# Last mixture-of-experts layer: token lists in place of a scatter, output rows written slot by slot, one block

### Which function is being tuned?

```python
def _expert_ffn(x, w1, w2, w3):
    h = jax.nn.gelu(x @ w2 * (x @ w1), approximate=False)
    return h @ w3
...
vals, idx = jax.lax.top_k(logits, TOPK)                 # TOPK = 2
scores = jax.nn.softmax(vals, axis=-1)
mask3 = onehot * (pos < capacity)
token_mask = mask3.sum(-1).reshape(b, t, TOPK)
assign = jnp.einsum('tke,e->tk', mask3, jnp.arange(E)).astype(jnp.int32)
i_max = assign.reshape(b, t, TOPK).max(axis=-1)
for i in range(E):
    y = jnp.where((i_max == i)[..., None], _expert_ffn(x, W1[i], W2[i], W3[i]), y)
expert_outputs = jnp.where(token_mask[..., None] > 0, y[:, :, None, :], x[:, :, None, :])
out = jnp.einsum('btkD,btk->btD', expert_outputs, scores)
...
x = x + _L1_ffn_ref(_layernorm(x)[None], ...)[0]
```

### What was edited?

The scatter and its buffer go. VectorE builds, by comparisons, and TensorE, by 16 small matmuls, a table with the token numbers of each slot; empty places in a slot repeat its first token. The normed tokens are stored to DRAM as they are made, and GpSimd gathers each slot's tokens from there by the table. Experts without tokens get no slot, and the loop no longer computes ahead past the last slot. VectorE makes a base row for each token (the residual plus the second coefficient times the normed row, and the first coefficient in a 513th column), which SyncE stores to DRAM. For each slot GpSimd gathers the base rows, VectorE adds the coefficient times the down matmul's sums, straight from PSUM, and GpSimd scatters the result to the rows of the output. So GpSimd issues three indirect transfers for each slot, each after a copy of a column of the table; the buffers for the slot's tokens, base rows and output rows are single. ScalarE's copy out of PSUM, SyncE's stores, the last gather and the additions of the third block are gone, and all of it is in one block. The mask of the routing is computed in fewer operations.

```diff
--- before.py
+++ after.py
@@ -30,7 +30,7 @@
     H1 = e1_w1.shape[2]
     HK1 = H1 // P
     SLOTS0 = 2 * T // P + E + 1
-    SLOTS1 = T // P + E + 1
+    SLOTS1 = T // P + E - 1
     NOH = 4
     EPS = 1e-5
     BIG = 1e30
@@ -64,8 +64,8 @@
...
         slots0_y = dram("slots0_y", [SLOTS0 * P, D])
-        slots1_x = dram("slots1_x", [SLOTS1 * P, D])
-        slots1_y = dram("slots1_y", [SLOTS1 * P, D])
+        zeros_d = dram("zeros", [P, D])
+        base_d = dram("base_rows", [T, D + 1])
         X = sb("X", [P, NT, D])
@@ -75,12 +75,12 @@
         U = sb("U", [P, (2 * UPP + DOWNP) * PIECE + SPARE])
...
-        def scatter(pool, r, slots, choices, rows):
-
-            pool.wait_ge(r.dest_ready, 1)
-            for k in range(choices):
-                for i in range(NT):
-                    nc.gpsimd.indirect_dma_start(slots, bass.IndirectOffsetOnAxis(dest_i[:, k, i:i + 1], 0),
-                                                 rows[:, i, :], None).then_inc(r.scattered, 16)
-            pool.wait_ge(r.scattered, 16 * NT * choices)
-
...
@@ -622,6 +618,9 @@
                 sp.wait_ge(out1_done, NT)
                 for e in range(5, E):
                     load_mix(e)
+                for i in range(NT):
+                    sp.wait_ge(base_ready, i + 1)
+                    sp.dma_start(base_d[i * P:(i + 1) * P, :], BASE[:, i, :]).then_inc(base_out, 16)
...
-                scatter(pool, r1, slots1_x, 1, XN)
...
+                for i in range(NT):
+                    pool.wait_ge(r1.normed, i + 1)
+                    pool.dma_start(xn_d[i * P:(i + 1) * P, :], XN[:, i, :]).then_inc(xn_out, 16)
+                pool.wait_ge(xn_out, 32 * NT)
+                def tokens1(j):
+                    nc.gpsimd.tensor_copy(x_idx, slot1_tok[:, ds(j, 1)]).then_inc(x_here, 1)
+                    pool.wait_ge(x_here, j + 1)
+                    pool.sem_inc(all_stored, 1)
+                    nc.gpsimd.indirect_dma_start(x1_slot, None, xn_d, bass.IndirectOffsetOnAxis(x_idx, 0)).then_inc(x1_in, 16)
+                def rows1(j):
+                    nc.gpsimd.tensor_copy(base_idx, slot1_tok[:, ds(j, 1)]).then_inc(base_here, 1)
+                    pool.wait_ge(base_here, j + 1)
+                    pool.sem_inc(all_stored, 1)
+                    nc.gpsimd.indirect_dma_start(base_slot, None, base_d, bass.IndirectOffsetOnAxis(base_idx, 0)
+                                                 ).then_inc(base_in, 16)
+                def sums1(j):
+                    pool.wait_ge(y1_sb, j + 2)
+                    nc.gpsimd.tensor_copy(out_idx, slot1_tok[:, ds(j, 1)]).then_inc(out_here, 1)
+                    pool.wait_ge(out_here, j + 1)
+                    pool.sem_inc(all_stored, 1)
+                    nc.gpsimd.indirect_dma_start(out, bass.IndirectOffsetOnAxis(out_idx, 0), out_slot, None
+                                                 ).then_inc(out_stored, 16)
+                pool.wait_ge(lists_ready, 2)
+                tokens1(0)
+                for j in (1, 2):
+                    pool.wait_ge(x1tr_ps, j)
+                    tokens1(j)
+                pool.wait_ge(base_out, 16 * NT)
+                rows1(0)
+                pool.wait_ge(r1.dest_ready, 1)
+                total1 = pool.value_load(rtab1[0:1, 2 * E:2 * E + 1], min_val=T // P, max_val=SLOTS1)
+                final1 = pool.value_load(rtab1[0:1, 1:2], min_val=T // P - 1, max_val=SLOTS1 - 1)
+                known = pool.value_load(rtab1[0:1, 2:3], min_val=T // P - 3, max_val=SLOTS1 - 3)
+                with pool.Fori(0, known) as j:
+                    pool.wait_ge(x1tr_ps, j + 3)
+                    tokens1(j + 3)
+                    sums1(j)
+                    rows1(j + 1)
+                with pool.Fori(known, final1) as j:
+                    sums1(j)
+                    rows1(j + 1)
+                sums1(final1)
+                pool.wait_ge(out_stored, total1 * 16)
+                pool.sem_inc(all_stored, 1)
...
+                flags = nexp[:, 0:2, :].rearrange("p (k a) e -> p k a e", a=1).broadcast_to([P, 2, NT, E])
+                hits = region(8704 + 3 * NT * E, 2, NT * E).rearrange("p k (i e) -> p k i e", e=E)
+                hots = region(8704 + NT * E, 2, NT * E).rearrange("p k (i e) -> p k i e", e=E)
+                own(nc.vector.tensor_scalar(dest[:, :, :], sm[:, 0:2, :], -1.0, float(E), ALU.mult, ALU.add))
+                dve.wait_ge(r1.pairs_ps, 1)
+                own(nc.vector.tensor_scalar(nexp[:, 0:2, :], PS[:, 5, 0:2 * E].rearrange("p (a e) -> p a e", a=2), float(T), None,
+                                            ALU.is_ge))
+                own(nc.vector.tensor_tensor(hits, hots, flags, ALU.mult))
+                own(nc.vector.tensor_reduce(kept, hits, AX, ALU.add))
+                own(nc.vector.tensor_tensor(kept, kept, over_tiles(last_tok[:, :], P, 2, NT), ALU.mult))
+                own(nc.vector.tensor_scalar(kept, kept, -1.0, 1.0, ALU.mult, ALU.add))
+                own(nc.vector.tensor_tensor(dest[:, :, :], dest[:, :, :], kept, ALU.mult))
+                own(nc.vector.tensor_tensor(sm[:, 0, :], dest[:, 0, :], dest[:, 1, :], ALU.max))
+                nc.vector.tensor_tensor(oh_b[:, :, :], e_idx[:, :, :], spread(sm[:, 0, :], P, NT, E),
+                                        ALU.is_equal).then_inc(r1.mask_ready, 1)
...
+                dve.wait_ge(r1.pos_ps, 1)
+                own(nc.vector.scalar_tensor_tensor(cmp8[:, :, :], spread(PS[:, 1, 0:E], P, E, 8), float(P), k128[:, :, :], ALU.add,
+                                                   ALU.is_gt))
+                own(nc.vector.tensor_reduce(nexp[:, 0, :], cmp8[:, :, :], AX, ALU.add))
+                own(nc.vector.tensor_tensor(cmp8[:, :, :], before[:, :, :], over_tiles(nexp[:, 0, :], P, E, E), ALU.mult))
+                own(nc.vector.tensor_reduce(nexp[:, 1, :], cmp8[:, :, :], AX, ALU.add))
+                own(nc.vector.tensor_scalar(nexp[:, 2, :], nexp[:, 1, :], float(P), None, ALU.mult))
+                own(nc.vector.tensor_tensor(rt[:, 4], PS[:, 0, 0:NT * E].rearrange("p (i e) -> p i e", i=NT),
+                                            over_tiles(nexp[:, 2, :], P, NT, E), ALU.add))
+                own(nc.vector.tensor_tensor(rt[:, 3], rt[:, 4], oh_b[:, :, :], ALU.mult))
+                own(nc.vector.tensor_reduce(dest[:, 0, :], rt[:, 3], AX, ALU.add))
+                dve.wait_ge(ranks_ready, 3)
+                own(nc.vector.tensor_tensor(slot1_ge, spread(dest[:, 0, :], P, NT, SLOTS1), over_tiles(slot1_lo, P, NT, SLOTS1),
+                                            ALU.is_ge))
+                own(nc.vector.tensor_reduce(slot1_of, slot1_ge, AX, ALU.add))
+                nc.vector.tensor_tensor(slot1_hot, spread(slot1_of, P, NT, SLOTS1), over_tiles(slot1_no, P, NT, SLOTS1),
+                                        ALU.is_equal)
+                own(nc.vector.tensor_scalar(place1_in, slot1_of, -float(P), float(P + 1), ALU.mult, ALU.add))
+                own(nc.vector.tensor_tensor(place1_in, place1_in, dest[:, 0, :], ALU.add))
+                own(nc.vector.scalar_tensor_tensor(first_in, place1_in, 1.0, tok1, ALU.is_equal, ALU.mult))
+                nc.vector.tensor_tensor(slot1_first, slot1_hot, spread(first_in, P, NT, SLOTS1), ALU.mult)
+                for i in range(NT):
+                    last = nc.vector.tensor_scalar(place1_hot[:, i, :], rank1_up, place1_in[:, i:i + 1], tok1[:, i:i + 1],
+                                                   ALU.is_equal, ALU.mult)
+                last.then_inc(list_hots, 1)
+                own(nc.vector.tensor_tensor(nexp[0:1, 2, 0:1], nexp[0:1, 0, E - 1:E], nexp[0:1, 1, E - 1:E], ALU.add))
+                nc.vector.tensor_scalar(rtab1[0:1, 0:1], nexp[0:1, 2, 0:1], -2.0, None, ALU.add)
+                nc.vector.tensor_scalar(rtab1[0:1, 1:2], nexp[0:1, 2, 0:1], -1.0, None, ALU.add)
+                nc.vector.tensor_scalar(rtab1[0:1, 2:3], nexp[0:1, 2, 0:1], -3.0, None, ALU.add)
+                nc.vector.tensor_copy(rtab1[0:1, 2 * E:2 * E + 1], nexp[0:1, 2, 0:1])
+                own(nc.vector.tensor_tensor(slot_cmp[0:1, :, :], over_tiles(nexp[0:1, 1, :], 1, SLOTS1 + 1, E),
+                                            slot_idx[0:1, :, :], ALU.is_le))
+                own(nc.vector.tensor_reduce(slot_row[0:1, :], slot_cmp[0:1, :, :], AX, ALU.add))
+                nc.vector.tensor_scalar(expert_of[0:1, :], slot_row[0:1, :], -1.0, None, ALU.add).then_inc(r1.dest_ready, 1)
+                dve.wait_ge(list_ps, 2)
+                own(nc.vector.tensor_scalar(list_f, PS[:, 5, 64:64 + SLOTS1], 0.0, None, ALU.is_equal))
+                own(nc.vector.tensor_tensor(list_f, list_f, PS[:, 5, 80:80 + SLOTS1], ALU.mult))
+                nc.vector.scalar_tensor_tensor(slot1_tok, list_f, -1.0, PS[:, 5, 64:64 + SLOTS1], ALU.add,
+                                               ALU.add).then_inc(lists_ready, 1)
...
```

(200 more changed lines are left out.)

91 lines of the change are left out of this document (removed).

### What does the profiler show before the change?

One profiled execution on the slowest core, in us unless ns is written; L12 is line 12 of the kernel. 1 busy time (PEld: TensorE's weight loads), 2 busy tenths in 40 slices (PEclk: granted clock), 3 DMA queues, 4 the chain that ended last, 5 costly groups with the idle time before them and its releaser, 6 DMA issues. The chain is left out here.

```text
span 1144.5 us, 29954 instructions
## 1 busy us (share of the span) xinstructions
PE 998.5 (87%) x11880; PEld 775.0 (68%) x11881; DVE 644.6 (56%) x1287; ACT 392.7 (34%) x640; POOL 89.8 (8%) x135
## 2 busy tenths in 40 slices
PE   4799895898899999998999999999999499719990
PEld 2244443887889999987988999999998144504440
DVE  6998677998883376588422211248423475613334
ACT  1243334667752263575211111135313421201110
POOL 2000010010000000000000000000000400030003
PEclk9799997899989999998999999999999699859995
DMA  8331153499983066489300000024620480432225
GB/s 285 137 145 38 38 215 111 160 350 347 351 323 122 18 225 251 165 315 335 147 18 9 18 18 18 9 92 166 219 81 13 138 278 17 143 114 67 90 92 183
DMA packets 67680, 167.69 MB, mean 147 GB/s; under 512 B 5824, under 2 KB 18560, under 8 KB 67520
## 3 DMA queue, kind: packets, MB, share of 16 engines
q1 hardware_dynamic: 58688, 142.10, 34.5%
q0 software_dynamic: 6080, 19.93, 5.6%
q10 hardware_dynamic: 2880, 5.24, 1.2%
HBM read 143.40 MB, written 25.95 MB: 148 GB/s over the span
## 5 line engine op out<-in xcount | busy, mean ns | idle before, releaser
L1259 PE MATMUL PS<-R,U 128*128 128x128 f16 x9600 | 553.0, 221 | 21.2 <-DVE R L822 17.5
L1259 PEld LDWEIGHTS PS<-R,U 128*128 128x128 f16 x9600 | 548.8, 99 | 27.5 <-DVE R L822 18.4
L448 DVE SCALAR_TENSOR_TENSOR U<-U 128x1024 f16<-128x1024 f32 x192 | 222.2, 1217 | 47.8 <-ACT U L444 46.2
L444 ACT ACTIVATE U<-U 128x1024 f16<-128x1024 f32 x192 | 186.6, 1050 | 75.5 <-issue 67.6
L1259 PE MATMUL PS<-U,R 128*128 128x512 f16 x480 | 107.0, 379 | 0.0
L1539 ACT ACTIVATE R<-PS,R 128x128 f32<-128x128 f32 x160 | 44.5, 369 | 131.3 <-PE PS L1259 131.3
L822 DVE SCALAR_TENSOR_TENSOR R<-PS,R 128x512 f16<-128x512 f32 x20 | 13.8, 688 | 133.7 <-ACT R L1517 133.7
L1167 PE MATMUL PS<-U,R 128*128 x312 | 76.2, 406 | 13.2 <-DVE U L782 12.1
L1259 PEld LDWEIGHTS PS<-U,R 128*128 128x128 f16 x480 | 46.0, 98 | 52.2 <-DVE R L843 0.5
L782 DVE TENSOR_SCALAR U<-R 128x1024 f16 x156 | 74.7, 479 | 0.2
L1167 PEld LDWEIGHTS PS<-U,R 128*128 x312 | 32.2, 103 | 56.9 <-issue 26.5
(11 more groups left out here) (302 smaller groups left out, 794.1 us busy)
## 6 DMA issues: line engine op xcount, KB each, us to landing
U<-in_L_ffn_wv_dram SPq DMA_DIRECT2D x32, 1024.0 KB, 8.6
U<-in_L_ffn_w_dram SPq DMA_DIRECT2D x30, 1024.0 KB, 5.5
U<-in_L_ffn_wg_dram SPq DMA_DIRECT2D x28, 1024.0 KB, 7.4
U<-in_L_ffn_W_dram SPq DMA_DIRECT2D x24, 512.0 KB, 9.2
slots_y<-R ACTq DMA_DIRECT2D x20, 256.0 KB, 2.6
slots_x<-R SPq DMA_DIRECT2D x1, 4352.0 KB, 15.4
edge_counts<-R SPq DMA_DIRECT2D x16, 256.0 KB, 2.0
U<-in_L_ffn_wg_dram SPq DMA_DIRECT2D x2, 2048.0 KB, 15.3
```

Source lines behind the costliest of these rows:

```text
L444: nc.scalar.activation(half(block, 0, range(PIECE)), piece, ACT.Copy, scale=W_UP).then_inc(hi_done, 1)
L448: nc.vector.scalar_tensor_tensor(half(block, 1, range(PIECE)), piece, W_UP, half(block, 0, range(PIECE)), ALU.mult, ALU.subtract).then_inc ...
L1259: last = nc.tensor.matmul(out, left(a), right(b), start=(start and n == 0 and a + b == 0), stop=(stop and n == len(pairs) - 1 and a == 1))
```

### What were the times without the change?

| | |
|---|---|
| time, median of 3 runs (lowest to highest) | 1148.53 us (1147.56 to 1150.76) |
| the profiled execution's own time | 1146.15 us |
| its span in the trace | 1144.5 us |
| TensorE matmul busy | 998.5 us (87%) |
| TensorE weight load busy | 775.0 us (68%) |
| VectorE busy | 644.6 us (56%) |
| ScalarE busy | 392.7 us (34%) |
| GpSimd busy | 89.8 us (8%) |
| DMA, mean over the span | 147 GB/s |

### What was predicted before the run?

The prediction took GpSimd to replace TensorE as the loop's bound, at about 6.9 us a slot through single buffers. Hand-over, loop and end summed to 29 us off the span, less some contention: 1121 us, from 1108 to 1138.

### Faster or slower?

New time over old: 0.9913, so faster.

The changed kernel took 1138.96 us (median; 1136.87 to 1141.09), against 1148.67 us: a ratio of 0.9913, 95% interval 0.9889 to 0.9938. It is faster by 0.9%, where 2.4% was forecast. The profiled execution took 1138.18 us, its span is 1136.4 us.

A forecast was written before the change was run, and what follows sets the result against it.

The forecast's parts named there:

- That the time would fall: Whole kernel: faster by over 0.3% at chance 0.93, within 0.3% at 0.03, slower at 0.04.
- The empty expert's slot: Slot loop: expert 0 drops out, leaving 13 slots where 14 stores started before.
- The end, forecast at 4 us from the last sums: End of the kernel: one copy, one scatter and its landing, about 4 us, ending near 1115 us.
- the 20.7 us from the first scatter to TensorE's first transposes: Hand-over before the change, 1005.28 to 1025.94 us, ascribed to the scatter, the change of block and a load.
- The period, forecast at 6.9 us: Slot loop: chain through single buffers of sums issued 2.1, base rows copied 1.0, landed 2.9 to 3.6, VectorE 0.75 us.
- GpSimd replaces TensorE as the bound: Slot loop: TensorE set 5.85 us a slot before; GpSimd's three transfers take 6.4 us, the chain about 6.9.
- the dropped slot would about pay for the slower period: Slot loop: having 13 slots, not 14, was to about offset the longer time of each slot.
- The start, forecast near 1012 us of the trace: Hand-over: table at about 1007 us, first gather about 3.6 us to first use, TensorE begins near 1012; 14 us gained.
- the forecast end at 1115: Trace end: first sums near 1028 us, twelve periods to 1111, then about 4 us to near 1115.
- contention: Allowance for VectorE and GpSimd contending, taken off the 29 us gain in span; the prediction gave it no size.
- The larger time that it named as its risk: Slot loop: indirect transfers of about 3 us instead of 2.1 make the period above 9.5 us, time near 1152 us.

### Why the forecast had the direction right and missed the size

The measured gain of 9.7 us is the balance of large terms that oppose each other. Joining the blocks, gathering by lists and writing output rows as they come took 11.3 us out of the stretch from the routing to the first slot and 15.1 us out of the end; no run takes these three apart. The slot loop gave 14.3 us back: it has 13 slots, one less, but a slot takes 7.50 us, not 5.82. The main cause of the small gain is a ring of steps: each slot's sums must be copied, scattered, and followed by a gather into a single buffer for base rows before the next slot's sums can be made. With a second buffer for the base rows and their gather issued ahead of the scatter, the kernel took 1116.92 us, not 1138.96 (20 us less when each is set against the kernel before timed beside it), a period 5.79 us, and TensorE was busy throughout the loop again.

**That the time would fall, by taking away two changes of block, the scatter and the last gather: right.** The first transposes came 21.9 us after the routing began, where it had been 33.2 us, and from the last sums to the end 28.0 us became 12.9 us. The empty expert's slot is gone, as forecast: 13 sums, where 14 slots were stored.

**The end, forecast at 4 us from the last sums: wrong, it was 12.9 us.** This was the step with the largest miss. The forecast added a copy, a scatter and its landing, which with VectorE's last sum took 5 us (1123.5 to 1128.6). It left out GpSimd's drain, the instruction that closes its part of the block, which took 7.5 us with all engines idle. Such drains had been in the trace of before, 4.3 us of one between the scatter and the second block and two more hidden behind other work, but not in the rows that add up busy time. The forecast put the 20.7 us from the first scatter to TensorE's first transposes down to the scatter, the change of block and a load, without a part for the drain. With one more drain put where GpSimd waits for the table of token numbers, the last one fell to 3.2 us and the kernel took 1133.04 us (3.9 us less by the ratios). In the four drains that began with all transfers landed (4.3, 7.5, 4.3 and 3.2 us, for 52, 91, 52 and 39 transfers) a transfer costs 0.082 to 0.083 us.

**The period, forecast at 6.9 us and bound by the single buffers: the mechanism was right, the size too small by 0.6 us.** Taken 12 times that is 7 us. The ring in the trace is VectorE's sum 0.75, 0.17 to hand over, the scatter's copy, gap and issue 2.03, the next copy and gap 1.0, and a landing of 3.3 to 3.9 us: 7.3 to 7.9 us. The forecast had named 2.9 to 3.6 us for the landing and reckoned near its lower end, without the hand-over. That it is a ring, and not GpSimd's work or the bytes, is shown by the order alone: with the base rows gathered before the scatter a period took 6.90 us and the kernel 1130.38 us (6.4 us less by the ratios). So the forecast's words that GpSimd replaces TensorE as the bound are half right: the ring runs through GpSimd's queue, but GpSimd itself stood idle for 1.2 us of each period. The forecast also said that the dropped slot would about pay for the slower period. One slot of 5.8 us does not pay for twelve periods that are 1.7 us longer, which is 20 us; the remark was wrong even by the forecast's own 6.9 us (12 x 1.05 = 12.6 us), though the sum did not use it.

**The start, forecast near 1012 us of the trace: 4.7 us late.** Some 2 us of that came from ahead of the routing and the table was ready 0.4 us later than estimated beside that. The rest is the first gather of tokens, which took 6.1 us, where 3.6 us was taken from the last block of the kernel before. That was its first gather, with no store beside it; the last five, beside one another and the output's stores, took 5.0 to 6.7 us to land, which the trace had shown beforehand. When the stores of base rows (residual and normed part of each token, made ahead of the loop) were held back until it had landed, it took 4.0 us (one execution), but the wait only moved to the base rows.

Added up in the trace: 4.7 us at the start, 0.8 up to the first sums, 7.0 in the loop and 8.9 at the end make the 21.4 us between the forecast end at 1115 and the measured 1136.4. The forecast time, 1121 us, had 1.5 us for contention in it and started from the median, which lay above the profiled execution; so 18 us are missing there. The larger time that it named as its risk, about 3 us for each indirect transfer on GpSimd, did not come about: copy, gap and issue took 2.0 us in every form of the loop.

The Trainium skill, in "Perfetto Trace Analysis", section "DMA Instruction — SWDGE (GPSIMD)", says that the profiled interval of a transfer issued by GpSimd ends when its descriptors are written, not when the data has moved. The trace agrees: the gathers of base rows show 0.98 us and land 3.3 to 3.9 us after they start. Reading the interval as the cost would make the ring 2.3 us too short or more.

### What carries over to other kernels?

When a pipeline's result goes out and its next input comes in through one queue and single buffers, add up the ring (work, copy of the indices, issue, landing) and not only each engine's share; here GpSimd showed 3.5 us of work in a slot of 7.50 us, and the ring through its queue still set the time. One more buffer of 257 KB, with the gather issued ahead of the scatter, gave about twice the gain of the whole change. When a change moves the last work of a program to GpSimd, look in the trace for the drains that end its blocks, which no sum of busy time shows, and drain once where the engine is idle anyway. Before a term is trusted, the idle gap in front of a block should be divided into landing, drain and start.

### What did the runs show that was not expected?

GpSimd's drain grows with the number of transfers that it issued since its last drain, 0.083 us each over 39, 52 and 91 transfers, when all of them have landed before it begins. At the end of the changed kernel it began only when GpSimd had passed its last wait, so the program ended 7.5 us after all data had landed. Two drains of the kernel before that began with transfers still under way (3.5 us after 16 loads, 12.6 us after 8 gathers) do not follow that price; they ended 0.7 and 0.4 us after the last landing.

An indirect transfer by a copied column of indices costs GpSimd a copy of 0.2 us, a gap of 0.8 us in which nothing is shown, and 0.97 us of issue, in the first layer's loop and in the last one. Where transfers followed one another without a copy, in the scatter of the kernel before, the gap was 0.30 us; what fills the rest of the 0.8 us is not shown.
